# Sharing the product of the states with C between VectorE and GpSimd in a state-space phase

## The edit

GpSimd gets a new function weigh(n), which multiplies the second half of the channels by the spread C, one state behind its dBu; VectorE's product keeps the first half, still from PSUM. As GpSimd takes C from SBUF, ScalarE copies the spread C into a new tile csp after the decay of each n (take_c). The new semaphores c_copied and hc1_ready order this: the second identity matmul of each n, the scan two steps on and the reuse of csp wait for GpSimd's half, and the reuse of ps_c and VectorE's product wait for the copy.

```diff
--- before.py
+++ after.py
@@ -190,6 +190,7 @@
         lr = sb("lr", [DT_RANK, CH])
         bc = sb("bc", [64, CH], F32R)
         bsp = sb("bsp", [P, 2, CH])
+        csp = sb("csp", [P, 2, CH])
         dA = sb("dA", [P, 2, H2, CH])
         dBu = sb("dBu", [P, 2, H2, CH])
         hs = sb("hs", [P, 2, H2, CH])
@@ -218,10 +219,12 @@
         dtx_ready = sem("dtx_ready")
         b_full, c_full = sem("b_full"), sem("c_full")
         b_copied = sem("b_copied")
+        c_copied = sem("c_copied")
         da_ready, dbu_ready = sem("da_ready"), sem("dbu_ready")
         scanned = sem("scanned")
         kept = sem("state_kept")
         hc_ready = sem("hc_ready")
+        hc1_ready = sem("hc1_ready")
         y_added = sem("y_added")
         y_step = sem("y_step")
         stored = sem("s_stored")
@@ -285,14 +288,15 @@
                 def spread_c(n):
 
                     wait_from(pe, hc_ready, it * STATE + max(n - 1, 0))
+                    wait_from(pe, c_copied, it * STATE + max(n - 1, 0))
                     nc.tensor.matmul(ps_c[n % 2][:], pick[:, STATE + n, :], bc[:], start=True, stop=True).then_inc(c_full, 1)
 
                 def add(n):
 
-                    pe.wait_ge(hc_ready, it * STATE + n + 1)
                     if n == 0:
                         wait_from(pe, y_step, it * 2)
                     for h in range(H2):
+                        pe.wait_ge((hc_ready, hc1_ready)[h], it * STATE + n + 1)
                         last = nc.tensor.matmul(ps_y[:, h, :], ident[:], hc[:, n % 2, h, :],
                                                 start=(n == 0), stop=(n == STATE - 1))
                     last.then_inc(y_added, 1)
@@ -371,9 +375,15 @@
                     nc.scalar.copy(bsp[:, n % 2, :], ps_b[n % 2][:]).then_inc(b_copied, 1)
 
                 act.wait_ge(sp_dve, it * 5 + 5)
+                def take_c(n):
+                    act.wait_ge(c_full, it * STATE + n + 1)
+                    wait_from(act, hc1_ready, it * STATE + max(n - 1, 0))
+                    nc.scalar.copy(csp[:, n % 2, :], ps_c[n % 2][:]).then_inc(c_copied, 1)
+
                 for n in range(STATE):
                     take_b(n)
                     decay(n)
+                    take_c(n)
                 act.wait_ge(px_full, it * 5 + 5)
                 wait_from(act, stored, it * 16)
                 nc.scalar.activation(so[:], ps_a[:, 0, :], ACT.Identity, bias=vec[:, 10:11]).then_inc(so_ready, 1)
@@ -385,6 +395,13 @@
         @block.gpsimd
         def _(pool):
             def body(it):
+                def weigh(n):
+
+                    pool.wait_ge(scanned, it * STATE + n + 1)
+                    pool.wait_ge(c_copied, it * STATE + n + 1)
+                    wait_from(pool, y_added, it * STATE + max(n - 1, 0))
+                    nc.gpsimd.tensor_tensor(hc[:, n % 2, 1], hs[:, n % 2, 1], csp[:, n % 2, :], ALU.mult).then_inc(hc1_ready, 1)
+
                 pool.wait_ge(dtx_ready, it + 1)
                 for n in range(STATE):
 
@@ -392,6 +409,9 @@
                     wait_from(pool, scanned, it * STATE + max(n - 1, 0))
                     nc.gpsimd.tensor_tensor(dBu[:, n % 2], dtx[:], bsp[:, n % 2, :].unsqueeze(1).broadcast_to([P, H2, CH]),
                                             ALU.mult).then_inc(dbu_ready, 1)
+                    if n:
+                        weigh(n - 1)
+                weigh(STATE - 1)
 
             body(0)
             with pool.Fori(1, CHUNKS) as it:
@@ -456,6 +476,7 @@
                     dve.wait_ge(da_ready, it * STATE + n + 1)
                     dve.wait_ge(dbu_ready, it * STATE + n + 1)
                     wait_from(dve, hc_ready, it * STATE + max(n - 1, 0))
+                    wait_from(dve, hc1_ready, it * STATE + max(n - 1, 0))
                     wait_from(dve, kept, it * STATE + n)
                     for h in range(H2):
                         i = nc.vector.tensor_tensor_scan(hs[:, n % 2, h, :], dA[:, n % 2, h, :], dBu[:, n % 2, h, :],
@@ -463,10 +484,9 @@
                     i.then_inc(scanned, 1)
                     dve.wait_ge(scanned, it * STATE + n + 1)
                     nc.vector.tensor_copy(state[:, n, :], hs[:, n % 2, :, CH - 1]).then_inc(kept, 1)
-                    dve.wait_ge(c_full, it * STATE + n + 1)
+                    dve.wait_ge(c_copied, it * STATE + n + 1)
                     wait_from(dve, y_added, it * STATE + max(n - 1, 0))
-                    nc.vector.tensor_tensor(hc[:, n % 2], hs[:, n % 2], ps_c[n % 2][:].unsqueeze(1).broadcast_to([P, H2, CH]),
-                                            ALU.mult).then_inc(hc_ready, 1)
+                    nc.vector.tensor_tensor(hc[:, n % 2, 0], hs[:, n % 2, 0], ps_c[n % 2][:], ALU.mult).then_inc(hc_ready, 1)
 
                 dve.wait_ge(y_added, (it + 1) * STATE)
                 for h in range(H2):
```

## The computation

```python
x_dbl = x @ x_proj_w.T
dt_lr, Bm, Cm = jnp.split(x_dbl, [dt_rank, dt_rank + d_state], axis=-1)
dt = jax.nn.softplus(dt_lr @ dt_proj_w.T + dt_proj_b)
A = -jnp.exp(A_log)
deltaA = jnp.exp(dt[..., None] * A)
deltaBu = (dt * x)[..., None] * Bm[:, :, None, :]

def step(h, inp):
    dA_t, dBu_t, C_t = inp
    h = dA_t * h + dBu_t
    y_t = jnp.einsum('bdn,bn->bd', h, C_t)
    return (h, y_t)
```

## Where the time went without the edit

| quantity | value |
|---|---|
| median of 3 runs | 4621.03 us (4620.78 to 4622.5) |
| the profiled execution's own time | 4604.86 us |
| its span in the profile | 4603.0 us |
| VectorE busy, whole span | 3496.7 us (76%) |
| GpSimd busy, whole span | 2209.7 us (48%) |
| ScalarE busy, whole span | 2558.8 us (56%) |
| TensorE matmul busy, whole span | 3763.9 us (82%) |

### Its profile

The page is one execution under the profiler, slowest core; times in us unless marked ns, Lnnn a source line. Parts: engine busy times, 40 slices in busy tenths (PEclk is TensorE's granted clock), DMA queues, the critical chain, the costliest instruction groups (busy, mean ns, idle before and its releaser), DMA issues. The chain is left out here.

```text
span 4603.0 us, 129514 instructions
## 1 busy us (share of the span) xinstructions
PE 3763.9 (82%) x50656; PEld 2369.5 (51%) x50848; DVE 3496.7 (76%) x4510; ACT 2558.8 (56%) x3985; POOL 2209.7 (48%) x2059
## 2 busy tenths in 40 slices
PE   3566665656999888898898988989889898898986
PEld 1122221213666566665666666666666665666664
DVE  5777887776777777877777777778777787777874
ACT  2333333333666666666666666666666666666664
POOL 1323333224555555555555555555555555555552
PEclk7777777667999999999999999999999999999998
DMA  1000000002443444434444444444444444444443
GB/s 33 3 3 2 2 0 2 2 2 68 119 112 94 101 109 111 111 93 101 112 115 105 98 100 114 111 104 99 99 118 111 99 101 97 116 111 101 99 99 94
DMA packets 122698, 376.44 MB, mean 82 GB/s; under 512 B 35273, under 2 KB 41041, under 8 KB 112817
## 3 DMA queue, kind: packets, MB, share of 16 engines
q1 hardware_dynamic: 122224, 368.87, 32.8%
HBM read 50.11 MB, written 4.19 MB: 12 GB/s over the span
## 5 line engine op out<-in xcount | busy, mean ns | idle before, releaser
L1138 POOL TENSOR_TENSOR pr<-pr,qinv 128x512 f32<-128x512 f32 x384 | 422.2, 1120 | 1347.1 <-DVE pr L1245 1347.1
L799 PE MATMUL ring<-xin,wqk 128*128 128x256 f32 x3072 | 739.6, 387 | 96.9 <-issue 54.2
L799 PEld LDWEIGHTS ring<-xin,wqk 128*128 128x128 f32 x3072 | 575.9, 192 | 325.6 <-issue 152.9
L393 POOL TENSOR_TENSOR dBu<-dtx,bsp 128x1024 f32<-128x1024 f32 x128 | 324.7, 2540 | 748.3 <-DVE dtx L453 432.0
L980 ACT ACTIVATE sqs<-ring 128x512 f32<-128x512 f32 x768 | 441.9, 593 | 284.5 <-PE ring L799 284.1
L296 PE MATMUL ps_y<-hc,m_ident 128*128 128x512 f32 x512 | 376.5, 876 | 242.1 <-DVE hc L468 242.1
L1026 ACT COPY prt<-ps_p 64x1024 f32<-64x1024 f32 x384 | 386.5, 1006 | 337.5 <-PE ps_p L859 335.3
L1207 DVE SCALAR_TENSOR_TENSOR sines<-ring,parq,tabs 128x512 f32<-128x512 f32 x768 | 570.4, 743 | 0.0
L1252 DVE TENSOR_REDUCE ssum<-pr 128x16 f32<-128x1024 f32 x192 | 233.9, 1218 | 385.1 <-ACT pr L1009 383.6
L461 DVE TENSOR_TENSOR_SCAN hs<-dA,state,dBu 128x512 f32<-128x512 f32 x256 | 508.0, 2024 | 21.2 <-POOL dBu L393 21.2
L1128 POOL TENSOR_TENSOR qr<-qr,moved 128x512 f32<-128x512 f32 x384 | 498.6, 1319 | 3.6 <-DMA moved<-sines 3.6
(11 more groups left out here) (130 smaller groups left out, 6167.4 us busy)
## 6 DMA issues: line engine op xcount, KB each, us to landing
moved<-sines SPq DMA_DIRECT2D x1536, 128.0 KB, 2.3
vals<-vals SPq DMA_DIRECT2D x96, 768.0 KB
tabs<-in_tables SPq DMA_DIRECT2D x49, 512.0 KB, 3.5
vals<-vals SPq DMA_DIRECT2D x96, 128.0 KB
vals<-vhalo SPq DMA_DIRECT2D x96, 128.0 KB
vhalo<-vals SPq DMA_DIRECT2D x95, 128.0 KB, 2.4
wqk<-in_wqk SPq DMA_DIRECT2D x12, 512.0 KB, 4.5
wv<-in_wv SPq DMA_DIRECT2D x6, 512.0 KB, 5.0
```

Of the source, the lines that this page charges most:

```text
L799: last = nc.tensor.matmul(ps_of(job)[:, TILE * c:TILE * (c + 1)], wqk[:, kq, 4 * o + 2 * g + c, :], xin[:, b, :], start=True, stop=True)
L1138: nc.gpsimd.tensor_tensor(v, v, factor.unsqueeze(2).broadcast_to([P, NWIN, 2 * WIN]), ALU.mult).then_inc(q_scaled, 1)
```

## On the chip

The edit cost 0.96% of the run time.

The changed kernel takes 4665.92 us (median, 4658.55 to 4674.15) against 4621.76 us for the kernel before in the same comparison: a ratio of 1.0096, 95% interval 1.0072 to 1.0119. It is 44 us slower.

What follows compares the result with a forecast made beforehand. VectorE, never idle in the state loop, was taken as the bound: a step of 0.71 + 2.45 + 0.5 + 2.05 = 5.7 us, 0.45 more than before, over some 120 steps adds 54 us; forecast 4675 us, between 4638 and 4725.

Steps and rivals of the forecast that it cites:

- A scan gains next to nothing while GpSimd multiplies: State loop: a pair of VectorE scans takes 2.45 us with GpSimd silent, 4.50 us with a dBu wholly inside.
- The halved product gains 0.54 us a step: State loop: VectorE's product with C from PSUM falls from 1.22 us to about 0.68, saving 0.54 us a step.
- The half product costs the scan about 0.5 us and dBu falls wholly inside, 2.05 us: State loop: GpSimd's new 1.18 us instruction overlaps the next scan by 0.62 us, costing about 0.5; dBu behind it adds 2.05.
- ScalarE's copies fit in its idle time: State loop: 16 more ScalarE copies a chunk, 0.58 us each, fit in the time ScalarE is idle.
- 0.45 us in some 120 steps is 54 us: State loop: a step grows by 0.45 us to 5.7 us, over some 120 of the 128 steps, 54 us in all.
- Nothing outside the loop changes: Rest of the kernel: the forecast placed the change in the state loop and gave no time for any other stage.

## Review

### Why the prediction was right, and where it was lucky

The kernel was forecast to be slower, 4675 us between 4638 and 4725; it takes 4665.92 us, 44 us more than before. The main cause is that VectorE's scans and GpSimd's multiplying exclude each other: moving half of a product to GpSimd saved VectorE 68.3 us and lengthened its scans by 102.8 us, 508.0 to 610.8 us. With GpSimd's new product cut to one column (the rest of that half of the product left out), and all else of the change kept, the kernel took 4575.64 us against 4613.19 us of before, and the state-space stage ended 90 us earlier than with the change. So what lengthens that stage is GpSimd's multiplying, and not the copies or the waits; the waits cost something elsewhere, as the last point says.

- *A scan gains next to nothing while GpSimd multiplies.* Right. A pair of scans takes 2.45 us alone, 4.50 us with GpSimd's product of dtx and B (dBu) inside, 4.93 us with dBu and the end of the half product. The data do not matter: with the kernel before and one more GpSimd product on private tiles, nearly every pair rose to 4.5 us and the kernel from 4613.19 to 4647.82 us. The Trainium skill, "SBUF — State Buffer", section "SBUF: two separate sides", calls the port pair that VectorE and GpSimd share an exclusive lock, taken by VectorE operations with two SBUF inputs against GpSimd operations that read SBUF. The traces agree: the scan (dA and dBu, both in SBUF) is held up, and the product with C, which takes one input from PSUM, keeps its 1.22 us beside GpSimd. Whether a GpSimd instruction that reads no SBUF would leave the scan alone was not tried.
- *The halved product gains 0.54 us a step.* Right: 1.221 to 0.687 us, read from another VectorE instruction of 512 columns from PSUM.
- *The half product costs the scan about 0.5 us and dBu falls wholly inside, 2.05 us.* Right in kind, slightly high: 4.93 less 2.45 is 2.48 us for both, of 2.55 forecast. Taking GpSimd's instruction as half a dBu gave 1.18 us; it takes 1.27.
- *ScalarE's copies fit in its idle time.* Right: 74.9 us of copies, and VectorE waits 0.3 us in all for them.
- *0.45 us in some 120 steps is 54 us.* Too large: the loop's scans, products and state copies grew by 32.5 us (102.8 less 68.3 less 2.0), and the stage by 34.1 us in the profiles. The step before was taken from two neighbours as 5.26 us, where the 14 inner steps of a chunk average 5.31 to 5.33; the step after averages 5.65 and not 5.7 us; and the first and the last step of each chunk are no losers. The first is held up by its dBu alike in both and gets 0.53 us shorter; the last has no dBu beside its scans (2.45 us before, 2.88 with the end of the half product after) and keeps 0.1 us of the gain. That is 0.34 us in 112 steps, 38 us, less some 0.64 us in each of 8 chunks, 5 us.
- *Nothing outside the loop changes.* This was assumed and not argued, and it is wrong. The change adds waits to TensorE's instruction stream, and the unchanged layers behind it run longer. The kernel before with such waits alone, all already fulfilled, took 4636.12 us against 4613.19 us, with only 2.7 us of it in the state-space stage. So the forecast's 54 us came out near the measured 44 because a term that was too large stood in for one that was missing. That is luck in the number; the mechanism forecast for the loop is the one that the runs show. How much of the 44 us lies in the layers can't be sized closely: 34.1 us in the loop's stage leave about 10 by the medians, the kernel with the waits alone gives about 20, and the two profiles show 34.

### What to carry to other kernels

Work moved from VectorE to GpSimd is not free because GpSimd is idle on the page (48% busy here): ask which VectorE instructions slow down while GpSimd runs, and look at where in the step the moved work will push GpSimd's other instructions. Here the free place was the time of VectorE's product that reads PSUM, 1.22 us a step; the change filled that place and halved it at once. Two neighbouring steps of different length, with the other engine's row beside them, price this before anything is built; the mean over a whole chunk prices it more closely (5.32 us a step here, and not 5.26).

### What the runs showed of the hardware that was not expected

TensorE stalls for 2.3 to 3 us in each pass of the layers' loop at its first matmul, and again at a place that differs between the kernels with the short and the long instruction stream ahead of the loop: 133 more executed waits in the stage before moved the later stall and cost the kernel 23 us (4613.19 to 4636.12 us), more than half of what the whole change cost. Where the stall has moved, the granted clock also falls to 1.2 GHz more often: between 1180 and 4400 us in 4 spells (13.7 us in all) in the kernel before and 8 (26.8 us) in the one with the extra product, in 17 (71.7 us) after the change, 16 (58.0 us) with one column and 13 (64.9 us) with the waits alone. That may be why TensorE's matmuls take 24.0 us longer in the layers after the change; no run takes the two apart.

The stalls fit a wait for instructions. The profile has a DMA queue that it calls "instruction", with 451 transfers of 16 KB in a run. Between 1180 and 4400 us TensorE has 52 such stalls of over 1 us in the kernel before and 42 after the change, and all 52 and 40 of the 42 end at a fixed time after a transfer of that queue has landed: 2.2 to 2.4 us at the loop's first matmul, 1.2 to 1.7 us elsewhere. No run moved the transfers alone, so this is not shown to be the cause. What is shown is that a change in one stage can lengthen a stage that it doesn't touch, here by half a per cent of the kernel; comparing the stages of the two traces separately shows it.
